# Expert tiles in pairs, and reciprocals by logarithm and exponential, in layer 0 of a four-layer model

## Chip, cores and metric

The program runs on one core of a Trainium2 chip, in fp32 throughout. The metric is the device time of one execution in microseconds (us); of several executions the median is given.

## What is computed

Four layers, each a token mixer and a feed-forward part. Only layer 0 is touched by the change. Its input is 8 batches of 512 tokens with 256 channels. Its mixer is a recurrence over the tokens of a batch, and its feed-forward part is a mixture of 16 experts, four of them for each token:

```python
# mixer: recurrence over time t for each batch and channel
p = maximum(pp, u + kk); e1 = exp(pp - p); e2 = exp(u + kk - p)
y = (e1 * aa + e2 * vv) / (e1 * bb + e2)
...
x = x + sigmoid(r) * y
kk = square(relu(h2s @ Wck)); x = x + sigmoid(h2s @ Wcr) * (kk @ Wcv)

# feed-forward: top 4 of 16 experts
scores = sigmoid(x @ gate_w.T); idx = top_k(scores + gate_b, 4)
h = silu(gate) * up          # gate, up = split(x @ w13_e.T)
y = y + c_e[:, None] * (h @ w2_e.T)
```

## The kernel before

The kernel is written engine by engine. Each of the five engines has its own program, in the order in which it is written, and the engines wait for one another by semaphores. An instruction that waits holds back all that stands behind it on its engine. SyncE (SP) only issues DMAs.

Layer 0 has three stages, one behind the other with a barrier between: `layer0_project`, `layer0_experts` and `layer0_mix`.

**The expert stage** (`layer0_experts`, line 666 on). The tokens have been sorted by expert into 159 tiles of 128 rows, in DRAM (`sorted0_scratch`). For each tile j TensorE does four groups of work, each into one bank of a ring of six PSUM banks: `turn_sorted` (two transposes), `up` (two matmuls of 256 columns, the expert's weights picked by a register), `turn_hidden` (one transpose) and `down` (one matmul of 256 columns). They are staggered: at step s the engine does `turn_sorted(s+2)`, `up(s+1)`, `turn_hidden(s)`, `down(s-1)`. ScalarE follows with `sorted_columns`, `silu`, `hidden_columns` and `y_rows`, one for each group. VectorE does one multiply for each tile, `hide(j)` (L812).

VectorE's main work in the stage is another: the recurrence of the mixer, 512 time steps of five small dependent instructions (L791, L795, L801, L803, L805) cut into 1024 half steps. A `hide(j)` is put behind half step `HIDE_FROM + HIDE_EVERY * j`, so from 20 on and every 6.3 half steps. In the first part of the stage the routing of the later batches stands between the half steps too.

SP brings the tiles in and takes the results out, four tiles to a DMA of 512 KB, with two buffers each (`sorted_in`, `y_out`). Its program is one list:

```python
for g in range(LOADS0 + 2):
    if g < LOADS0:
        if g >= 2:
            sp.wait_ge(*side.when_filled("sorted", tiles0_of(g - 2)[-1]))
        ...
        sp.dma_start(sorted_in[g % 2] ...)          # L754, load g
    if g >= 2:
        sp.wait_ge(*side.when_freed("down", tiles0_of(g - 2)[-1]))
        sp.dma_start(io.y0_scratch ..., y_out[g % 2])  # L760, store g-2
```

So load g+1 stands in the queue behind store g-2, which waits until ScalarE has copied the last result (`y_rows`, L870) of load g-2.

**The mixing stage** (`layer0_mix`, line 883 on) takes the batches one after another. `values(i)` on VectorE forms the mixer's output y from the recurrence: reciprocals of 1 + q and of bonus + q, each 128x1024 (L1072, L1078), a product with q shifted by a token (L1075), a scan (L1081), and three elementwise operations (L1089, L1093, L1096). ScalarE prepares both sums in `read_q` (L1171), which reads q with a stride. TensorE then, for a batch i: `up(i)` first half, `turn_y(i+1)`, `up(i)` second half, `receptance(i)`, `turn_hn(i+1)`, `down(i)` (L988). VectorE, in its turn i: `finish(i-1)`, `new_rows(i+1)` (L1105), `measure(i+1)`, `values(i+2)`, `combine(i-1)`. ScalarE squares the first half of the up product, does `read_q(i+2)`, normalises rows of the next batch (L1181), squares the second half, then `gate_rows` and `columns`.

Of the kernel before, what the change touches and what calls it, by code (L numbers as in the profile page):

```python
# [13 lines left out]

# [10 lines left out]
P = 128  # L25
# [632 lines left out]
HIDE_FROM, HIDE_EVERY = 20, (63, 10)  # L658
COUNT_BEHIND = 1
# [6 lines left out]
def layer0_experts(nc, io, keep):  # L666

    with ExitStack() as stack:
# [4 lines left out]
        sortedT = [room.sb(f"sortedT{n}", KD, P) for n in range(2)]  # L673
        silu_g = [room.sb(f"silu_g{n}", INTER0) for n in range(2)]
        hidden = [room.sb(f"hidden{n}", INTER0) for n in range(2)]
        hiddenT = [room.sb(f"hiddenT{n}", P) for n in range(2)]
# [14 lines left out]
        @block.tensor  # L691
        def _(pe):

            def turn_sorted(j):
                pe.wait_ge(sorted_landed[(j // PER_LOAD0) % 2], ONE + DMA * (j // PER_LOAD0 // 2 + 1))
                ps = side.take("sorted", j)
                pe.wait_ge(*side.bank_free("sorted", j))
                for k in range(KD):
                    last = nc.tensor.transpose(ps[:, k * P:(k + 1) * P],
                                               sorted_in[(j // PER_LOAD0) % 2][:, j % PER_LOAD0, k * P:(k + 1) * P], ident[:])  # L700
                last.then_inc(side.filled("sorted", j), 1)

            def up(j, e):
                pe.wait_ge(*side.when_freed("sorted", j))
                ps = side.take("up", j)
                pe.wait_ge(*side.bank_free("up", j))
                for k in range(KD):
                    w = w_expert[:, bass.ds(e, 1), k * UP:(k + 1) * UP].rearrange("p a d -> p (a d)")
                    last = nc.tensor.matmul(ps[:, 0:UP], sortedT[j % 2][:, k, :], w, start=(k == 0), stop=(k == KD - 1))  # L709
                last.then_inc(side.filled("up", j), 1)  # L710

            def turn_hidden(j):
                pe.wait_ge(*side.when_freed("up", j))
                ps = side.take("hidden", j)
                pe.wait_ge(*side.bank_free("hidden", j))
                nc.tensor.transpose(ps[:, 0:P], hidden[j % 2][:], ident[:]).then_inc(side.filled("hidden", j), 1)

            def down(j, e):
                pe.wait_ge(*side.when_freed("hidden", j))
                ps = side.take("down", j)  # L720
                pe.wait_ge(*side.bank_free("down", j))
                w = w_expert[:, bass.ds(e, 1), KD * UP:KD * UP + D].rearrange("p a d -> p (a d)")
                nc.tensor.matmul(ps[:, 0:D], hiddenT[j % 2][:], w, start=True, stop=True).then_inc(side.filled("down", j), 1)

            for loaded in keep.expert_in:
                pe.wait_ge(loaded, 2 * DMA)
            expert = {}
            for s in range(-2, TILES0 + 1):
                if 0 <= s + 2 < TILES0:
                    if s + 2 == LIST_AT[1]:  # L730
                        pe.wait_ge(routing.experts_ready, ONE + 1)
                    expert[s + 2] = pe.value_load(keep.expert_int[0:1, s + 2:s + 3], min_val=0, max_val=EXPERTS0 - 1)
# [33 lines left out]
        def _(pool):  # L766
# [4 lines left out]
            for t in range(first, NT):  # L771
                for n in range(TOP0):
                    pool.wait_ge(*side.when_filled("up", behind * (TOP0 * (t - first) + n) // scatters))
# [5 lines left out]
        def _(dve):  # L779
# [28 lines left out]
            def hide(j):  # L808
                dve.wait_ge(silu_ready, ONE + j + 1)
                if j >= 2:  # L810
                    dve.wait_ge(*side.when_filled("hidden", j - 2))
                nc.vector.tensor_tensor(hidden[j % 2][:], silu_g[j % 2][:], side.bank("up", j)[:, INTER0:UP],  # L812
                                        ALU.mult).then_inc(side.freed("up", j), 1)

            halves, tiles = iter(range(2 * T)), iter(range(TILES0))
# [7 lines left out]
            due = {HIDE_FROM + HIDE_EVERY[0] * j // HIDE_EVERY[1] for j in range(TILES0)}  # L823
            assert len(due) == TILES0
# [19 lines left out]
        def _(act):  # L844

            def sorted_columns(j):
                act.wait_ge(*side.when_filled("sorted", j))
                if j >= 2:
                    act.wait_ge(*side.when_filled("up", j - 2))
                nc.scalar.copy(sortedT[j % 2][:].rearrange("p k c -> p (k c)"),  # L850
                               side.bank("sorted", j)[:, 0:D]).then_inc(side.freed("sorted", j), 1)

            def silu(j):
                act.wait_ge(*side.when_filled("up", j))
                if j >= 2:
                    act.wait_ge(*side.when_freed("up", j - 2))
                nc.scalar.activation(silu_g[j % 2][:], side.bank("up", j)[:, 0:INTER0], ACT.Silu).then_inc(silu_ready, 1)

            def hidden_columns(j):
                act.wait_ge(*side.when_filled("hidden", j))  # L860
                if j >= 2:
                    act.wait_ge(*side.when_filled("down", j - 2))
                nc.scalar.copy(hiddenT[j % 2][:], side.bank("hidden", j)[:, 0:P]).then_inc(side.freed("hidden", j), 1)

            def y_rows(j):
                g = j // PER_LOAD0
                act.wait_ge(*side.when_filled("down", j))
                if j % PER_LOAD0 == 0 and g >= 2:
                    act.wait_ge(y_stored[g % 2], ONE + DMA * (g // 2))
                nc.scalar.copy(y_out[g % 2][:, j % PER_LOAD0, :], side.bank("down", j)[:, 0:D]).then_inc(side.freed("down", j), 1)  # L870

            for s in range(-2, TILES0 + 1):
                if 0 <= s + 2 < TILES0:
                    sorted_columns(s + 2)
                if 0 <= s + 1 < TILES0:
                    silu(s + 1)
                if 0 <= s < TILES0:
                    hidden_columns(s)
                if 0 <= s - 1 < TILES0:
# [3 lines left out]
def layer0_mix(nc, io, keep):  # L883


    FF = 4 * D
    NF = FF // P
    with ExitStack() as stack:
# [7 lines left out]
        ones = room.sb("ones", 1)  # L896
# [4 lines left out]
        den = room.sb("den", KD, T)  # L901
# [3498 lines left out]
```

## Time and profile before

| | |
|---|---|
| median of 3 runs | 3397.14 us (3392.01 to 3397.51) |
| the profiled execution, its own time | 3399.43 us |
| span of the profile | 3397.7 us |
| expert stage, from its first transpose to the first DMA of the mixing stage | 220.6 to 543.9 us |
| mixing stage, from its first DMA to the last combine | 543.9 to 872.2 us |
| TensorE, VectorE, ScalarE, GpSimd busy over the span | 89%, 62%, 41%, 41% |

The profile is of one execution. Times in it are from the start of the span. Engines are PE (TensorE matmul), PEld (its weight load), DVE (VectorE), ACT (ScalarE), POOL (GpSimd) and SP (SyncE; SPq are the DMAs that it issues). An entry in square brackets is the time for which the engine stood idle before the instruction, and what ended it. Each fp32 matmul stands in the profile as two records.

### The profile page before, as it was taken

Reading aid. Unit: us, or ns where it says so; the run is one execution under the profiler, and the core shown is the slowest. Engines: PE = TensorE matmul, PEld = TensorE weight load, DVE = VectorE, ACT = ScalarE, POOL = GpSimd, SP = SyncE. Lnnn points to the kernel's source line nnn. Section 1 sums busy time; section 2 is a strip of 40 time slices with the busy share of each in tenths; the row PEclk is TensorE's granted clock in tenths of the full one; section 3 lists DMA queues with packets and bytes.
Section 4 is the critical chain, followed back from the end, with each engine's and each line's share of the span. In section 5 each row is a group of like instructions: output and inputs, shape, how many; then the busy total and the mean of one; then the engine's idle time right before and its main releaser. Section 6 shows DMA issues by size and latency. Waiting matters only on the chain. (4 is left out here: it accounts for less than half of the span.)

```text
span 3397.7 us, 46461 instructions
## 1 busy us (share of the span) xinstructions
PE 3025.7 (89%) x14629; PEld 1833.1 (54%) x14629; DVE 2115.2 (62%) x6568; ACT 1397.8 (41%) x3126; POOL 1391.7 (41%) x981
## 2 busy tenths in 40 slices
PE   7869995999599997999999999689999668999998
PEld 4447773666355554555555545465666445555554
DVE  4659998996444524566666654522223477888886
ACT  4435664544266661344444433122332333334331
POOL 1437000556154541122222211143005599999992
PEclk9889997999799998999999997799999879999998
DMA  5667543332300001000000000312222200000000
GB/s 180 238 227 233 164 150 106 113 115 80 131 1 1 1 1 44 7 20 1 19 20 19 19 13 13 134 65 83 88 86 89 86 0 7 7 7 7 7 7 13
DMA packets 138188, 221.08 MB, mean 65 GB/s; under 512 B 12896, under 2 KB 106336, under 8 KB 137184
## 3 DMA queue, kind: packets, MB, share of 16 engines
q1 hardware_dynamic: 99136, 146.92, 13.1%
q0 software_dynamic: 18432, 50.36, 4.7%
q10 hardware_dynamic: 20384, 20.84, 1.8%
q8 instruction: 126, 2.06, 0.3%
q14 instruction: 110, 0.90, 0.1%
HBM read 107.45 MB, written 110.62 MB: 64 GB/s over the span
## 5 line engine op out<-in xcount | busy, mean ns | idle before, releaser
L2322 DVE CUSTOM_DVE_ANT_0 a_ps_s<-a_ps_s,a_hide_row,a_fmax 128x384 f32<-128x384 f32 (+3 forms) x512 | 248.7, 554 | 111.5 <-PE a_ps_s L2026 111.5
L3615 POOL TENSOR_TENSOR c_prod<-c_q,c_k 128x2048 f32<-128x2048 f32 x64 | 287.0, 4510 | 36.5 <-DVE c_y L3675 22.4
L3615 POOL TENSOR_TENSOR c_prod<-c_att,c_v 128x2048 f32<-128x2048 f32 x64 | 286.8, 4507 | 17.8 <-DVE c_y L3675 17.8
L2234 POOL TENSOR_SCALAR_AFFINE_SELECT a_probs<-a_probs 128x512 f32<-128x512 f32 x128 | 79.9, 636 | 478.1 <-ACT a_probs L2511 478.1
L1527 POOL TENSOR_TENSOR a_probs<-a_probs,a_causal 128x512 f32<-128x512 f32 (+1 forms) x96 | 157.6, 1651 | 203.1 <-ACT a_probs L1756 203.1
L1756 ACT ACTIVATE a_probs<-a_ps_s 128x512 f32<-128x512 f32 (+1 forms) x384 | 171.1, 536 | 112.1 <-PE a_ps_s L1396 112.1
L3449 PE MATMUL c_side<-c_w_e,c_h2T 128*128 128x512 f32 x448 | 213.2, 634 | 0.8 <-DVEq L3822 0.8
L2511 ACT ACTIVATE a_probs<-a_ps_s 128x512 f32<-128x512 f32 (+1 forms) x384 | 171.6, 534 | 74.4 <-PE a_ps_s L2048 73.5
L709 PE MATMUL p_side<-pe_w_expert,p_sortedT 128*128 x636 | 176.5, 401 | 0.0
L2899 POOL DMA_INDIRECT b_rows<-y_scratch,b_slot_int x64 | 63.2, 987 | 239.4 <-issue 239.4
L3675 DVE TENSOR_REDUCE c_att<-c_prod 128x128 f32<-128x2048 f32 x64 | 143.5, 2278 | 22.6 <-POOL c_prod L3615 22.4
L3449 PEld LDWEIGHTS c_side<-c_w_e,c_h2T 128*128 128x128 f32 x448 | 91.1, 206 | 111.9 <-issue 109.1
L3675 DVE TENSOR_REDUCE c_y<-c_prod 128x128 f32<-128x2048 f32 x64 | 143.5, 2280 | 12.0 <-POOL c_prod L3615 8.0
L1051 POOL DMA_INDIRECT k_rows<-y_scratch,k_slot_int x128 | 130.8, 1022 | 38.0 <-issue 38.0
L2026 PE MATMUL a_ps_s<-a_kT,a_q_plain 16*128 16x384 f32 (+3 forms) x1024 | 138.3, 479 | 2.4 <-DVE a_q_slots L2322 1.0
L2768 PE MATMUL b_side<-b_w_expert,b_sortedT 128*128 x284 | 135.3, 599 | 0.3 <-ACT b_sortedT L3150 0.3
L111 POOL TENSOR_TENSOR p_ln_var_eps<-p_ln_moments,all_eps 128x4 f32<-128x4 f32 x8 | 8.2, 1022 | 309.0 <-DVE p_ln_moments L105 309.0
L801 DVE RECIPROCAL p_bounded<-p_grown 128x16 f32<-128x16 f32 x512 | 128.3, 251 | 0.0
L3034 DVE TENSOR_TENSOR b_hidden<-b_silu_g,b_side 128x256 f32<-128x256 f32 x71 | 29.8, 421 | 158.1 <-ACT b_silu_g L3157 158.1
L988 PE MATMUL p_side<-p_w_cv,p_kk 128*128 128x256 f32 x512 | 115.9, 388 | 12.4 <-ACT p_kk L1201 12.4
L1958 PE MATMUL a_side<-a_w_fold_v,a_hT 128*128 128x512 f32 x256 | 125.0, 611 | 0.0
L1958 PE MATMUL a_side<-a_w_fold_k,a_hT 128*128 128x512 f32 x256 | 124.6, 614 | 0.0
(508 smaller groups left out, 7267.6 us busy)
## 6 DMA issues: line engine op xcount, KB each, us to landing
p_sorted_in<-sorted_scratch SPq DMA_DIRECT2D x39, 512.0 KB, 5.0
y_scratch<-p_y_out SPq DMA_DIRECT2D x39, 512.0 KB
sorted_scratch<-all_zero ACTq DMA_DIRECT2D x1, 12160.0 KB, 60.4
sorted_scratch<-all_zero SPq DMA_DIRECT2D x1, 9088.0 KB, 30.0
b_sorted_in<-sorted_scratch SPq DMA_DIRECT2D x17, 512.0 KB, 4.6
y_scratch<-b_y_out SPq DMA_DIRECT2D x17, 512.0 KB, 3.2
sorted_scratch<-all_zero ACTq DMA_DIRECT2D x1, 8192.0 KB, 38.0
all_x_res<-x SPq DMA_DIRECT2D x8, 512.0 KB, 5.4
```

The costliest lines, as they stand in the source:

```text
L709: last = nc.tensor.matmul(ps[:, 0:UP], sortedT[j % 2][:, k, :], w, start=(k == 0), stop=(k == KD - 1))
L1051: nc.gpsimd.indirect_dma_start(rows[:, own_rows(i, n, t), :], None, io.y0_scratch, bass.IndirectOffsetOnAxis(ap=keep.slot_int[:, n, TT * i ...
L1527: nc.gpsimd.tensor_tensor(lead, lead, allowed, ALU.mult).then_inc(masked, 1)
L1756: nc.scalar.activation(probs[g % 2][:, j, T * part:T * part + PART_LEN[part]], ps_s[:, j, 0:PART_LEN[part]], ACT.Square, scale=HD ** -0.5) ...
L1958: last = nc.tensor.matmul(ps, hT[i % 2][:, k, t * P:(t + 1) * P], w[:, k, 2 * pair * D:2 * (pair + 1) * D], start=(k == 0), stop=(k == KD ...
L2026: last = nc.tensor.matmul(ps_s[:, j, at:at + (t + 1) * P], q_plain[u % 2][at_rows, t * P:(t + 1) * P], kT[at_rows, g, 0:(t + 1) * P], star ...
L2322: last = nc.vector.tensor_tensor_reduce(out=there, in0=there, in1=hide_row[:, (TT - 1 - t) * P:], scale=HD ** -0.5, scalar=fmax[i % 2][:, ...
L2511: nc.scalar.activation(probs[:, j, T * part:T * part + PART_LEN[part]], ps_s[:, j, 0:PART_LEN[part]], ACT.Exp, scale=HD ** -0.5).then_inc( ...
L2768: last = nc.tensor.matmul(ps, sortedT[j % 2][:, k, :], w, start=(k == 0), stop=(k == KD - 1))
L3449: last = nc.tensor.matmul(ps, h2T[:, a, t * P:(t + 1) * P], w_e[:, a, 2 * pair * D:2 * (pair + 1) * D], start=(a == 0), stop=(a == KD - 1))
L3615: nc.gpsimd.tensor_tensor(out, left[:, heads].broadcast_to([P, HALF, HEADS, HD]), right.broadcast_to([P, HALF, HEADS, HD]), ALU.mult).then ...
L3675: nc.vector.tensor_reduce((y if kind else att)[:, t, there], prod[n % QUEUE][:].rearrange("p (h d) -> p h d", d=HD), AX.X, ALU.add).then_i ...
```

## The change

In the expert stage the unit of work becomes a pair of tiles: 80 pairs, with buffers and instructions of twice the width, one semaphore wait for a pair, and the same stagger, now counted in pairs. The matmuls are the same in number and shape; VectorE and ScalarE do one instruction where they did two. `hide(p)` comes behind half step 16 and then every 12.6. The count of the routing on TensorE comes behind step 0 instead of 1. The DMAs keep their size of four tiles and their order on SP.

In the mixing stage the two reciprocals of VectorE go. ScalarE copies q into a flat buffer and forms rough reciprocals as exp(-ln(small*(q + c)) + ln(small)); VectorE refines them by a Newton step, in eight instructions where it had four. `read_q` moves: batch i+3 is read at the end of turn i, behind `columns(i+1)`, beside `down(i)`; only batch 2 is still read between the squares.

```diff
-HIDE_FROM, HIDE_EVERY = 20, (63, 10)
-COUNT_BEHIND = 1
+HIDE_FROM, HIDE_EVERY = 16, (126, 10)
+COUNT_BEHIND = 0
+PAIRS0 = -(-TILES0 // 2)
+def pair0(p):
+    return range(2 * p, min(2 * p + 2, TILES0))
...
+            def turn_sorted(p):
+                g = pair0(p)[0] // PER_LOAD0
+                pe.wait_ge(sorted_landed[g % 2], ONE + DMA * (g // 2 + 1))
...
+                for n, j in enumerate(pair0(p)):
+                    for k in range(KD):
+                        last = nc.tensor.transpose(ps[:, n * D + k * P:n * D + (k + 1) * P],
+                                                   sorted_in[g % 2][:, j % PER_LOAD0, k * P:(k + 1) * P], ident[:])
+                last.then_inc(side.filled("sorted", p), 1)
...
-            for s in range(-2, TILES0 + 1):
+            for s in range(-2, PAIRS0 + 1):
...
                     turn_sorted(s + 2)
-                if 0 <= s + 1 < TILES0:
-                    up(s + 1, expert[s + 1])
-                if 0 <= s < TILES0:
+                if 0 <= s + 1 < PAIRS0:
+                    up(s + 1)
+                if 0 <= s < PAIRS0:
                     turn_hidden(s)
-                if 0 <= s - 1 < TILES0:
-                    down(s - 1, expert.pop(s - 1))
+                if 0 <= s - 1 < PAIRS0:
+                    down(s - 1)
...
-                        sp.wait_ge(*side.when_filled("sorted", tiles0_of(g - 2)[-1]))
+                        sp.wait_ge(*side.when_filled("sorted", tiles0_of(g - 2)[-1] // 2))
...
-                    sp.wait_ge(*side.when_freed("down", done[-1]))
+                    sp.wait_ge(*side.when_freed("down", done[-1] // 2))
...
+            def hide(p):
+                dve.wait_ge(silu_ready, ONE + p + 1)
...
+                nc.vector.tensor_tensor(hidden[p % 2][:, 0:n, :], silu_g[p % 2][:, 0:n, :], ups,
+                                        ALU.mult).then_inc(side.freed("up", p), 1)
...
             def values(i):
-                dve.wait_ge(q_read, ONE + 2 * i + 1)
+                at = CHAIN * i
+                dve.wait_ge(rough_ready, ONE + 2 * i + 1)
+                for k in range(KD):
+                    last = nc.vector.scalar_tensor_tensor(out=near_inv[:, k, :], in0=q_flat[:, k, 0:T], scalar=1.0,
+                                                          in1=inv[:, k, :], op0=ALU.add, op1=ALU.mult)
...
+                    last = nc.vector.scalar_tensor_tensor(out=near_den[:, k, :], in0=q_flat[:, k, 0:T],
+                                                          scalar=bonus[:, k:k + 1], in1=den[:, k, :],
+                                                          op0=ALU.add, op1=ALU.mult)
...
+                nc.vector.scalar_tensor_tensor(out=near_inv[:], in0=near_inv[:], scalar=-2.0, in1=inv[:],
+                                               op0=ALU.add, op1=ALU.mult).then_inc(chain, 1)
+                nc.vector.scalar_tensor_tensor(out=near_den[:], in0=near_den[:], scalar=-2.0, in1=den[:],
+                                               op0=ALU.add, op1=ALU.mult).then_inc(chain, 1)
+                for k in range(KD):
+                    last = nc.vector.scalar_tensor_tensor(out=near_inv[:, k, :], in0=near_inv[:, k, :], scalar=-1.0,
+                                                          in1=q_flat[:, k, 1:T + 1], op0=ALU.mult, op1=ALU.mult)
...
-                nc.vector.reciprocal(inv[:], inv[:]).then_inc(chain, 1)
-                    last = nc.vector.tensor_tensor(inv[:, k, :], inv[:, k, :], q_at(i, k, 1), ALU.mult)
-                nc.vector.reciprocal(den[:], den[:]).then_inc(chain, 1)
...
             def read_q(i):
                 act.wait_ge(y_ready, ONE + i)
+                for k in range(KD):
+                    last = nc.scalar.copy(q_flat[:, k, :], q_at(i, k, 0))
+                last.then_inc(q_read, 1)
+                nc.scalar.activation(inv[:], q_flat[:, :, 0:T], ACT.Ln, scale=SMALL,
+                                     bias=small[:, 0:1]).then_inc(logs_ready, 1)
+                for k in range(KD):
+                    last = nc.scalar.activation(den[:, k, :], q_flat[:, k, 0:T], ACT.Ln, scale=SMALL,
+                                                bias=small_bonus[:, k:k + 1])
+                for n, out in enumerate((inv, den)):
+                    nc.scalar.activation(out[:], out[:], ACT.Exp, scale=-1.0, bias=log_small[:, 0:1]).then_inc(rough_ready, 1)
...
                 squares(i, 0, NF // 2)
-                if i + 2 < B:
-                    read_q(i + 2)
+                if i == 0:
+                    read_q(2)
...
                 if i + 1 < B:
                     columns(i + 1)
+                if i + 3 < B:
+                    read_q(i + 3)
```

## Rows read from the trace of the kernel before

**Rows 1.** Windows: busy us of PE, PEld, DVE, ACT, POOL; granted clock; DMA share; GB/s.
```profile
400.00:500.00 100.00, 98.29 (x499) 73.64 (x498) 100.00 (x927) 61.79 (x222) 0.00 (x0) 1.00 0.48 147
700.00:740.00 40.00, 38.33 (x142) 25.29 (x141) 39.16 (x52) 21.47 (x32) 21.21 (x22) 1.00 0.34 106
```

**Rows 2.** Waits of the SP queue, 225 to 545 us: total, times, longest.
```profile
SPq L760 <- ACT p_y_out L870: 269.2, 40, 17.8
```

**Rows 3.** Timeline of ACT at 403 us.
```profile
403.39 0.37 ACT L870 COPY p_y_out<-p_side 128x256 f32<-128x256 f32 x1
```

**Rows 4.** Timeline of the SP queue: start, duration of the issue; loads 23 and 39.
```profile
404.19 0.52 SPq L754 DMA_DIRECT2D p_sorted_in<-sorted_scratch  x1
...
520.45 0.51 SPq L754 DMA_DIRECT2D p_sorted_in<-sorted_scratch  x1
```

**Rows 5.** The tile p_sorted_in: from issue of a load to landing, all 40 loads.
```profile
DMA to landing us min/median/max: 4.2/5.0/6.2
```

**Rows 6.** Timeline of PE, expert stage, 402 to 413 us.
```profile
402.73 0.62 PE L723 MATMUL p_side<-pe_w_expert,p_hiddenT 128*128 x2
...
405.18 0.39 PE L699 MATMUL p_side<-all_ident,p_sorted_in 128*128 128x128 f32 x2
...
406.49 0.60 PE L723 MATMUL p_side<-pe_w_expert,p_hiddenT 128*128 x2
406.93 0.38 PE L699 MATMUL p_side<-all_ident,p_sorted_in 128*128 128x128 f32 x2
...
412.30 0.41 PE L699 MATMUL p_side<-all_ident,p_sorted_in 128*128 128x128 f32 x2
```

**Rows 7.** Timeline of PE, mixing stage: the down products of turns 1, 3 and 6.
```profile
642.68 14.08 PE L988 MATMUL p_side<-p_w_cv,p_kk 128*128 128x256 f32 x64 [0.84 <-ACT p_kk L1201]
...
712.06 14.08 PE L988 MATMUL p_side<-p_w_cv,p_kk 128*128 128x256 f32 x64 [1.67 <-ACT p_kk L1201]
...
816.53 15.77 PE L988 MATMUL p_side<-p_w_cv,p_kk 128*128 128x256 f32 x64 [2.10 <-ACT p_kk L1201]
```

**Rows 8.** Timeline of DVE, mixing stage: new_rows of turn 1, and parts of values.
```profile
630.34 1.29 DVE L1105 TENSOR_TENSOR p_x<-p_side,p_xn 128x512 f32<-128x512 f32 x2 [0.63 <-PE p_side L944]
...
641.27 2.01 DVE L1075 TENSOR_TENSOR p_inv<-p_inv,k_scan 128x512 f32<-128x512 f32 x2
...
651.97 1.41 DVE L1089 SCALAR_TENSOR_TENSOR p_y<-p_v_sb,p_bonus,p_total 128x512 f32<-128x512 f32 x2
653.42 1.23 DVE L1093 TENSOR_TENSOR p_y<-p_y,p_den 128x1024 f32<-128x1024 f32 x1
```

**Rows 9.** Instruction groups by form, whole span: count | busy us, mean ns | idle before.
```profile
L1078 DVE RECIPROCAL p_den<-p_den 128x1024 f32<-128x1024 f32 x8 | 52.4, 6547 | 0.0
...
L812 DVE TENSOR_TENSOR p_hidden<-p_silu_g,p_side 128x128 f32<-128x128 f32 x159 | 44.5, 280 | 0.9 <-issue 0.4 <-PE p_side L699 0.2 <-ACT p_silu_g L857 0.2
...
L3034 DVE TENSOR_TENSOR b_hidden<-b_silu_g,b_side 128x256 f32<-128x256 f32 x71 | 29.8, 421 | 158.1 <-ACT b_silu_g L3157 158.1
...
L2503 ACT COPY a_yT<-a_ps_y 128x512 f32<-128x512 f32 x32 | 19.0, 594 | 94.1 <-PE a_ps_y L2062 94.1
...
L1171 ACT ACTIVATE p_inv<-k_scan,p_ones 128x512 f32<-128x512 f32 x16 | 17.8, 1160 | 23.4 <-DVE p_y L1096 23.4
```

**Rows 10.** Timeline of PE early in the expert stage, after a short and a long idle.
```profile
243.02 0.33 PE L716 MATMUL p_side<-all_ident,p_hidden 128*128 128x128 f32 x1 [0.94 <-DVE p_hidden L812]
...
244.25 1.11 PE L709 MATMUL p_side<-pe_w_expert,p_sortedT 128*128 x4
247.59 0.48 PE L716 MATMUL p_side<-all_ident,p_hidden 128*128 128x128 f32 x1 [2.23 <-DVE p_hidden L812]
...
249.23 1.71 PE L709 MATMUL p_side<-pe_w_expert,p_sortedT 128*128 x4
```

**Rows 11.** Groups by form, 0 to 1000 us: a table load of ScalarE in the first stage.
```profile
L562 ACT ACT_TABLE_LOAD x8 | 10.3, 1283 | 0.1
```

**Rows 12.** Timeline of ACT, mixing stage: the first square behind the down product.
```profile
727.98 0.60 ACT L1205 ACTIVATE p_kk<-p_side 128x512 f32<-128x512 f32 x1 [13.36 <-PE p_side L965]
```

More of the change, by code:

```diff
@@ L692, in _ @@
         def _(pe):
[L694 to L723, printed above, removed]
+            def turn_sorted(p):
+                g = pair0(p)[0] // PER_LOAD0
+                pe.wait_ge(sorted_landed[g % 2], ONE + DMA * (g // 2 + 1))
+                ps = side.take("sorted", p)
+                pe.wait_ge(*side.bank_free("sorted", p))
+                for n, j in enumerate(pair0(p)):
[3 more added lines that the diff above has]
+                last.then_inc(side.filled("sorted", p), 1)
@@ new lines, in up @@
+            def up(p):
+                pe.wait_ge(*side.when_freed("sorted", p))
+                ps = side.take("up", p)
+                pe.wait_ge(*side.bank_free("up", p))
+                for n, j in enumerate(pair0(p)):
+                    for k in range(KD):
+                        w = w_expert[:, bass.ds(expert[j], 1), k * UP:(k + 1) * UP].rearrange("p a d -> p (a d)")
+                        last = nc.tensor.matmul(ps[:, n * UP:(n + 1) * UP], sortedT[p % 2][:, n, k, :], w,
+                                                start=(k == 0), stop=(k == KD - 1))
+                last.then_inc(side.filled("up", p), 1)
@@ new lines, in turn_hidden, with down @@
+            def turn_hidden(p):
+                pe.wait_ge(*side.when_freed("up", p))
+                ps = side.take("hidden", p)
+                pe.wait_ge(*side.bank_free("hidden", p))
+                for n in range(len(pair0(p))):
+                    last = nc.tensor.transpose(ps[:, n * P:(n + 1) * P], hidden[p % 2][:, n, :], ident[:])
+                last.then_inc(side.filled("hidden", p), 1)
+            def down(p):
+                pe.wait_ge(*side.when_freed("hidden", p))
+                ps = side.take("down", p)
+                pe.wait_ge(*side.bank_free("down", p))
+                for n, j in enumerate(pair0(p)):
+                    w = w_expert[:, bass.ds(expert.pop(j), 1), KD * UP:KD * UP + D].rearrange("p a d -> p (a d)")
+                    last = nc.tensor.matmul(ps[:, n * D:(n + 1) * D], hiddenT[p % 2][:, n, :], w, start=True, stop=True)
+                last.then_inc(side.filled("down", p), 1)
@@ L859, in hidden_columns, with sorted_columns @@
[L859 to L868, printed above, removed]
+            def sorted_columns(p):
+                act.wait_ge(*side.when_filled("sorted", p))
+                if p >= 2:
+                    act.wait_ge(*side.when_filled("up", p - 2))
+                n = len(pair0(p))
+                nc.scalar.copy(sortedT[p % 2][:].rearrange("p n k c -> p (n k c)")[:, 0:n * D],
+                               side.bank("sorted", p)[:, 0:n * D]).then_inc(side.freed("sorted", p), 1)
@@ L869, in y_rows @@
+            def y_rows(p):
+                first, n = pair0(p)[0], len(pair0(p))
+                g, at = divmod(first, PER_LOAD0)
+                act.wait_ge(*side.when_filled("down", p))
+                if at == 0 and g >= 2:
                     act.wait_ge(y_stored[g % 2], ONE + DMA * (g // 2))
-                nc.scalar.copy(y_out[g % 2][:, j % PER_LOAD0, :], side.bank("down", j)[:, 0:D]).then_inc(side.freed("down", j), 1)
-            for s in range(-2, TILES0 + 1):
-                if 0 <= s + 2 < TILES0:
+                nc.scalar.copy(y_out[g % 2][:, at:at + n, :].rearrange("p n d -> p (n d)"),
+                               side.bank("down", p)[:, 0:n * D]).then_inc(side.freed("down", p), 1)
@@ L1080, in values @@
-                for k in range(KD):
-                    last = nc.vector.tensor_tensor_scan(total[:, k, 1:T + 1], v_sb[:, k, :], inv[:, k, :], 0.0,
+                    last = nc.vector.tensor_tensor_scan(total[:, k, 1:T + 1], v_sb[:, k, :], near_inv[:, k, :], 0.0,
                                                         ALU.add, ALU.mult)
                 last.then_inc(chain, 1)
-                dve.wait_ge(chain, ONE + CHAIN * i + 4)
+                dve.wait_ge(chain, ONE + at + 6)
                 if i:
```

126 lines of the change are left out of this document (73 added, 53 removed).

## Prediction

> **What bounds the kernel now.** The change touches two stages, so I read each by itself, and the shares over the span last of all.
>
> In the expert stage I first read the windows. From 400 to 500 us VectorE is busy without a gap, and TensorE for 98.29 of 100 us [rows 1]. VectorE carries the recurrence and sets the pace; TensorE is level with it. So whatever holds TensorE back for more than a few tenths of a us in a tile also stops VectorE, because `hide` waits for silu, and silu for `up`.
>
> Next I read the DMA queue, since it feeds TensorE. In all 40 stores SP stood waiting for `y_rows` of ScalarE, 269.2 us in total [rows 2]. The next load stands behind that store. The row for load 23 shows it: the copy of the last result starts at 403.39 and takes 0.37 [rows 3], and the load is issued at 404.19 [rows 4], 0.43 after the copy's end. A load lands 4.2 to 6.2 us after its issue, 5.0 in the median [rows 5]: here at about 409.2. TensorE turns its first tile at 412.30 [rows 6]. The margin is 3.1 us, and nothing shows it as a wait. It is this hidden margin that the argument rests on. Its length is counted in steps: between the `down` product that frees the store (402.73) and the transpose that needs the load (412.30) TensorE has five other tiles to turn, 9.57 us [rows 6].
>
> In the mixing stage the windows show two nearly full engines: VectorE 39.16 of 40 us, TensorE 38.33 [rows 1]. TensorE's timeline gives the room below: in a turn it stands idle only ahead of `down`, for 1.67 us in turn 3 [rows 7]. The same group in turn 1 waits only 0.84 [rows 7]; there VectorE's `new_rows` was itself waiting for TensorE [rows 8], so VectorE was not late. With VectorE quite free a turn would gain 1.67 - 0.84 = 0.83 us, and no more, since the rest is the chain from the turned y over the norms and squares to `down`.
>
> **The expert stage after the change.** The stagger stays, but a step is now two tiles. The load of tiles for pairs 2g+4 and 2g+5 stands behind the store that waits for `down` of pair 2g-1. That product is the last group of step 2g. The load is needed by `turn_sorted` of pair 2g+4, the first group of step 2g+2. Between lies one step, two tiles, where five tiles lay before. The buffers have not grown with the step.
>
> One step costs TensorE twice what a tile costs: from `turn_sorted` to `down` 1.31 us for a tile (405.18 to 406.49), so 2.62; `down` itself 0.44 (406.49 to 406.93), so 0.88 [rows 6]. A step is 3.50, about the same two tiles as before. The loop from one late load to the next is then, with each term for two tiles:
>
> - from landing to the start of `down`: 2.62 [rows 6];
> - from the start of `down` to the copy: 0.66 for one tile (402.73 to 403.39 [rows 3, 6]) and 0.44 for the second: 1.10;
> - `y_rows` of 128x512: 0.59, by the same copy elsewhere [rows 9];
> - end of the copy to issue of the load: 0.43 [rows 3, 4];
> - issue to landing: 5.0 [rows 5].
>
> That is 9.74 us for two pairs. Before, a load came every (520.45 - 404.19) / 16 = 7.27 us [rows 4]. TensorE works 7.0 of the 9.74 and waits 2.74. VectorE can't use the wait: `hide` of the pair behind the late load waits for its silu, and the half steps stand behind `hide` in order.
>
> The clock comes on top. After an idle of 2.23 us the next groups, from `turn_hidden` to the end of a tile's `up`, took 3.35 us (247.59 to 250.94); after one of 0.94 they took 2.34 [rows 10]. So the fall to the lower level cost 1.01. In the mixing stage 64 matmuls took 15.77 after an idle of 2.10, and 14.08 after 1.67 [rows 7]: 1.69. The bounds of this term are thus 0 and 1.69 for a load. I take the 1.01, as these are the groups that stand behind the late load, at two loads of three: of the idles of 1.67, 2.10 and 2.23 two were followed by a fall. That is 0.67, and the loop 10.41. The page "TensorE: Matmul & The Clock Gate" of the Trainium skill, section "HAM oscillation — how this bites in real kernels", describes this pattern, a wait for a DMA in every turn of a loop and a lower clock after each; by its rule the fall would come every time, and the loop would be 10.75.
>
> How many loads are late: the first three come while routing stands between the half steps and a `hide` comes seldom; from load 4 on the half steps run bare. That leaves 35 intervals up to load 39. The stage's start and its last steps stay within a us, as the last `hide` stands as many half steps before the end as it did, within four. Sum: 35 x (10.41 - 7.27) = +110 us. With the bounds of the landing, 4.2 and 6.2, it would be -28 or +42 against this; the mean of 35 loads should lie nearer to their median than to either end, so I allow 10.
>
> What the pairs save is small beside it. 159 multiplies of 0.280 become 80 of 0.421 [rows 9]: at most 10.8 us of VectorE, which now has idle time anyway. ScalarE's fewer copies are worth nothing, as it is busy 62 of 100 us [rows 1]. The earlier routing count I cost at nothing: it lies in the first 25 us of the stage, where TensorE waits for `hide` [rows 10]; if that cover were gone it would move the stage by its two matmuls, some 2 us.
>
> **The mixing stage after the change.** VectorE loses two reciprocals of 6.55 [rows 9] and the product of 2.0 [rows 8]: 15.1 us a batch. It gains three pairs of 128x512, 1.41 each, and two operations of 128x1024, 1.23 each [rows 8] (the second kind by a tensor_tensor of the same size; a third more would add 0.8): 6.7. Net 8.4 us less of some 34.7. That is not worth 8.4, since TensorE's own work is level with it: 0.83 a turn, for the five turns 2 to 6 in which VectorE was late: 4 us.
>
> ScalarE gains: two strided copies of 1.16 (they replace four such reads), logarithms and exponentials over 4096 columns in all, by 0.594 for 512 [rows 9], 4.75; and a table load of 1.28 [rows 11] for each change of function, two of them in the block: 9.6 us together, and one more when the sigmoid comes back. They stand where ScalarE idled for 13.36 us beside `down` [rows 12], so I cost them at nothing; if y of batch i+2 came late, the part that overlaps would delay the squares, at most 9.6 us once. The page "ScalarE: Activation LUTs", section "Table sets: the hidden batching unit", has ln and exp in one set; by that the block has one load and is 1.28 shorter, 1 us less at the start of the stage, where the block is not hidden, and the sum 3504. At that start VectorE's 8.4 less and ScalarE's 5.0 more (9.6 for the old four reads of 1.16) stand on one chain, and TensorE's first `up` waits for ScalarE; I take nothing for it. Bounds for the stage: -18, if every idle ahead of `down` and the slow products vanished, and +10, one block exposed.
>
> **The sum.** 3399.43 + 110 - 4 = 3505 us, by the profiled execution's own time, which is 2.3 above the median of the runs.
>
> **The rivals.**
>
> - *The clock never falls.* A wait of 2.74 is only somewhat longer than the 1.67 that left it alone. 35 x (9.74 - 7.27) = +86, less 4: 3482.
> - *The clock stays at the lower level through the stage.* Against it, TensorE still works 7 of 10 us. Its 3.50 on the loop would double: 13.24 for two pairs, +209, less 4: 3604.
> - *The load is in time and the kernel is not slower.* The place is `turn_sorted` of every other step. It decides at a landing of 3.50 - 0.22 - 0.59 - 0.43 = 2.26 us after issue or less (0.22 is the 0.66 less a tile's 0.44); the fastest of 40 took 4.2 [rows 5]. Then VectorE sets the pace again, with up to 10.8 saved, and 4 in the mixing stage: 3385 to 3395.
> - *The mixing stage pays.* If TensorE were not level with VectorE, 6 turns x 8.4 = -50: 3459. Against it stands 1.67 of idle in a turn.
> - *ScalarE's longer block holds the squares.* 9.6 less the old 4.6 in each of five turns, +25: 3534. Against it stands the idle of 13.36.
>
> **How the numbers follow.** The late load with a clock that falls in part: 60 in 100. Late load, no fall: 20. Lower clock throughout: 6. In time: 4. Mixing stage pays: 4. ScalarE's block: 6. The range goes from 3455 (no fall, landings 0.5 faster, 17 us, and a few us more from mixing) to 3560 (the full 1.69 at each load, 3541, and slower landings). By 0.2%, about what a measurement of this kernel can tell from no change, all cases but one are slower: 95, 2, 3.
>
> **What would show it.** The SP queue: loads of the expert stage some 10.4 us apart instead of 7.3, still 0.4 behind a store. TensorE: idle of about 2.7 us ahead of every second `turn_sorted`, ended by the DMA into `sorted_in`, some 95 us in all. VectorE: idle ahead of `hide`, ended by silu, busy about 70 of 100 us where it was 100. The barrier to the mixing stage near 654 us instead of 544. In the mixing stage a turn of about 33.9 us, with TensorE's idle ahead of `down` near 0.84, and VectorE no longer full. I would be wrong if the transposes show no wait for the DMA, if the loads are issued ahead of their stores, or if VectorE turns out not to stop.

## The result and the profile after

| | median us | runs | ratio to before, 95% interval |
|---|---|---|---|
| before | 3395.09 (3392.01 to 3397.51) | 4 | |
| the changed kernel | 3512.80 (3508.23 to 3520.15) | 4 | 1.0351 [1.0338, 1.0363] |

The change costs 118 us. The profiled execution of the changed kernel took 3520.15 us; its span is 3518.4, 120.7 more than the span before. Two marks place the difference. The mixing stage issues its first DMA at 659.51 us, where it did so at 543.93: the expert stage accounts for 115.6. From that DMA to the first instruction of VectorE in the next stage it was 331.82 us and is 333.84: the mixing stage adds 2.0. The remaining 3 us are less than the spread of the four runs. Lines are those of the changed kernel: the store is L775, the load L769, `turn_sorted` L707, `up` L718, `down` L736, `hide` L829, `y_rows` L893; in the mixing stage `down` is L1018.

The windows of the changed kernel, at the stretches of [rows 1], the second shifted with the stage; the columns are the same:

```profile
400.00:500.00 100.00, 73.34 (x345) 60.54 (x345) 71.49 (x641) 34.11 (x77) 0.00 (x0) 0.90 0.35 106
815.00:855.00 40.00, 37.99 (x143) 25.95 (x142) 26.91 (x46) 25.84 (x39) 20.46 (x20) 0.96 0.30 93
```

In the expert stage neither engine is full any more: VectorE fell from 100 to 71 of 100 us, TensorE from 98 to 73. In the mixing stage VectorE fell from 39 to 27 of 40, and TensorE stayed at 38.

The SP queue answers to [rows 4]: load 4, three loads in the middle with one store, and load 39, the last.

```profile
261.05 0.53 SPq L769 DMA_DIRECT2D p_sorted_in<-sorted_scratch  x1
...
400.38 0.51 SPq L769 DMA_DIRECT2D p_sorted_in<-sorted_scratch  x1
410.73 0.36 SPq L775 DMA_DIRECT2D y_scratch<-p_y_out  x1
411.14 0.51 SPq L769 DMA_DIRECT2D p_sorted_in<-sorted_scratch  x1
...
420.37 0.51 SPq L769 DMA_DIRECT2D p_sorted_in<-sorted_scratch  x1
...
635.53 0.51 SPq L769 DMA_DIRECT2D p_sorted_in<-sorted_scratch  x1
```

A load still follows its store by 0.4 us. From load 4 to load 39 there are 35 intervals: (635.53 - 261.05) / 35 = 10.70 us. Before, the same two loads were issued at 264.31 and 520.45: 7.32 apart.

The waits from 225 to 660 us (total, times, longest) show who pays, the first row to set beside [rows 2]:

```profile
SPq L775 <- ACT p_y_out L893: 395.4, 40, 21.7
...
DVE p_hidden L829 <- ACT p_silu_g L877: 119.0, 39, 4.9
...
PE p_side L707 <- DMA p_sorted_in<-sorted_scratch: 102.8, 36, 3.8
```

TensorE waits for the landing at 36 loads, 102.8 us in all; before there was no such wait. Behind it VectorE waits for silu at 39 multiplies, 119.0 us in all. TensorE's timeline, to set beside [rows 6], holds two loads in a row:

```profile
405.12 1.11 PE L707 MATMUL p_side<-all_ident,p_sorted_in 128*128 128x128 f32 x4 [2.54 <-DMA p_sorted_in<-sorted_scratch]
406.03 2.97 PE L718 MATMUL p_side<-pe_w_expert,p_sortedT 128*128 x8
...
409.06 1.03 PE L736 MATMUL p_side<-pe_w_expert,p_hiddenT 128*128 x4
...
415.85 0.66 PE L707 MATMUL p_side<-all_ident,p_sorted_in 128*128 128x128 f32 x4 [2.52 <-DMA p_sorted_in<-sorted_scratch]
416.35 1.89 PE L718 MATMUL p_side<-pe_w_expert,p_sortedT 128*128 x8
...
418.29 1.03 PE L736 MATMUL p_side<-pe_w_expert,p_hiddenT 128*128 x4
```

Both waits are 2.5 us long. After the second, TensorE goes on at full clock, and `down` starts 418.29 - 415.85 = 2.44 us behind the landing. After the first, the same matmuls take longer, and it is 409.06 - 405.12 = 3.94: the granted clock is 0.50, the lower of its two levels, from 405.2 to 408.0, and 1.00 from 416 to 419. ScalarE behind the second load, and then VectorE behind the first:

```profile
419.36 0.58 ACT L893 COPY p_y_out<-p_side 128x512 f32<-128x512 f32 x1 [0.44 <-PE p_side L736]
```

```profile
409.45 0.42 DVE L829 TENSOR_TENSOR p_hidden<-p_silu_g,p_side 128x256 f32<-128x256 f32 x1 [3.48 <-ACT p_silu_g L877]
```

And the landing, to set beside [rows 5], over the 40 loads:

```profile
DMA to landing us min/median/max: 4.0/5.0/6.0
```

In the mixing stage the length of a turn has not changed. TensorE's `down` in turns 1, 2 and 6, beside [rows 7]:

```profile
760.69 14.08 PE L1018 MATMUL p_side<-p_w_cv,p_kk 128*128 128x256 f32 x64 [1.69 <-ACT p_kk L1259]
795.39 14.08 PE L1018 MATMUL p_side<-p_w_cv,p_kk 128*128 128x256 f32 x64 [1.69 <-ACT p_kk L1259]
...
935.79 14.08 PE L1018 MATMUL p_side<-p_w_cv,p_kk 128*128 128x256 f32 x64 [1.27 <-ACT p_kk L1259]
```

A turn is 795.39 - 760.69 = 34.70 us, where it was 34.69 (712.06 [rows 7] less 677.37 for the turn ahead). The idle ahead of `down` is 1.69 us, in turn 1 too, although VectorE now has 13 of 40 us free. Something else has taken VectorE's place. The groups of GpSimd show it: the small norm operations of the mixing stage, in the kernel before, and then in the changed one (count | busy us, mean ns | idle before).

```profile
L114 POOL TENSOR_TENSOR p_ln_rstd<-p_ln_var_eps,all_neg_half 128x4 f32<-128x4 f32 x8 | 8.4, 1056 | 0.6
L111 POOL TENSOR_TENSOR p_ln_var_eps<-p_ln_moments,all_eps 128x4 f32<-128x4 f32 x8 | 8.2, 1022 | 309.0 <-DVE p_ln_moments L105 309.0
...
L1043 POOL TENSOR_TENSOR p_neg_mean<-all_zero,p_neg_mean 128x4 f32<-128x4 f32 x8 | 1.8, 229 | 0.6
L1041 POOL TENSOR_TENSOR p_neg_mean<-p_ln_moments,p_ln_rstd 128x4 f32<-128x4 f32 x8 | 1.7, 207 | 0.6
```

```profile
L115 POOL TENSOR_TENSOR p_ln_rstd<-p_ln_var_eps,all_neg_half 128x4 f32<-128x4 f32 x8 | 10.4, 1301 | 0.6
L112 POOL TENSOR_TENSOR p_ln_var_eps<-p_ln_moments,all_eps 128x4 f32<-128x4 f32 x8 | 8.2, 1021 | 411.4 <-DVE p_ln_moments L106 411.4
L1073 POOL TENSOR_TENSOR p_neg_mean<-all_zero,p_neg_mean 128x4 f32<-128x4 f32 x8 | 4.1, 518 | 0.6
L1071 POOL TENSOR_TENSOR p_neg_mean<-p_ln_moments,p_ln_rstd 128x4 f32<-128x4 f32 x8 | 2.5, 315 | 0.6
```

Three of the four operations grew, by 245, 289 and 108 ns in the mean, 0.64 us together. The chain of four took 2.70 us in a turn before (703.20 to 705.90) and takes 3.53 in turn 2 after (785.69 to 789.22), 0.83 more. That is just what `new_rows` gained: it began 1.57 us behind the start of the transposes that feed it (699.73 - 698.16 in the turn before), and now begins 0.74 behind it (782.21 - 781.47). TensorE's `down` hangs on this chain: the norms release ScalarE's normalisation, the squares stand behind it, and `down` behind the squares.

### The profile page after: what moved, and what is told of

Same layout as the page of the kernel before. It is cut to its first block and busy times, and to the rows that moved or that the text cites. A ratio compares the mean times of both kernels' runs of the same rounds, so it can differ in the third digit from the quotient of the medians.

```text
span 3518.4 us, 45520 instructions
## 1 busy us (share of the span) xinstructions
PE 3052.0 (87%) x14629; PEld 1873.1 (53%) x14629; DVE 2046.0 (58%) x6523; ACT 1406.1 (40%) x2856; POOL 1401.4 (40%) x981
## 5 line engine op out<-in xcount | busy, mean ns | idle before, releaser
L718 PE MATMUL p_side<-pe_w_expert,p_sortedT 128*128 x636 | 181.8, 438 | 0.0
L707 PE MATMUL p_side<-all_ident,p_sorted_in 128*128 128x128 f32 x318 | 59.1, 316 | 112.2 <-DMA p_sorted_in<-sorted_scratch 111.1
L718 PEld LDWEIGHTS p_side<-pe_w_expert,p_sortedT 128*128 128x128 f32 x636 | 137.2, 227 | 20.3
L1018 PE MATMUL p_side<-p_w_cv,p_kk 128*128 128x256 f32 x512 | 115.9, 388 | 13.6 <-ACT p_kk L1259 13.6
```

The costliest lines, as they stand in the source:

```text
L718: last = nc.tensor.matmul(ps[:, n * UP:(n + 1) * UP], sortedT[p % 2][:, n, k, :], w, start=(k == 0), stop=(k == KD - 1))
```

## The experiments

Two questions stand. Is the late load the whole of the 118 us, and is its place in the queue the cause? And why does the mixing stage give nothing back? Each ratio below is against runs of the kernel before on the same chip, whose median was 3396.8 to 3398.4 us.

**The expert stage alone.** The changed kernel with the old mixing stage: `layer0_mix` is that of before.

> The expert stage in pairs, the mixing stage as before. Theory (the load is late because it stands behind a store that now frees one step ahead of its need): the whole loss is here, the expert stage takes some 438 us where it took 323, loads come 10.7 us apart, and the kernel is 113 to 118 us slower than before, about 3510. Rival (the mixing part costs a good share of the loss): clearly less than 113.

Measured: 3510.2 us, ratio 1.0331 [1.0316, 1.0347]. The loads are 10.50 us apart from load 4 to load 39. The change of the expert stage is the loss, nearly all of it.

**The mixing stage alone.** The kernel before with the new `layer0_mix`.

> The mixing stage changed, the expert stage as before. By the trace of the changed kernel, whose mixing stage took 333.8 us from its first DMA to the first instruction of the next stage where it took 331.8: 2 us slower, within 0.2% of before. By the prediction's sum (0.83 us saved in each of five turns): 4 us faster. If GpSimd's four small operations on the norm are slowed by VectorE's new operations (3.5 us instead of 2.7 in the changed kernel), that shows here too, and TensorE's idle ahead of the down product stays at 1.7 us.

Measured: 3401.06 us, ratio 1.0009 [1.0000, 1.0019]. The mixing stage took 332.61 us, against 331.82 before. Like for like it is some 2.5 us longer: this profile holds one slow `down` of 15.77 us, in turn 0, and that of before holds two, in turns 0 and 6, at 1.69 us each. TensorE's idle ahead of `down` is 1.69 us in five turns, and GpSimd's operations take 1302, 517 and 315 ns as in the changed kernel. So the missing gain has nothing to do with the pairs.

**The load ahead of the store.** The changed kernel, with each store one place later in SP's list, so that the load no longer stands behind it:

```diff
-            for g in range(LOADS0 + 2):
+            for g in range(LOADS0 + 3):
...
-                if g >= 2:
-                    done = tiles0_of(g - 2)
+                if g >= 3:
+                    done = tiles0_of(g - 3)
```

The buffer and the semaphore of the store follow with `(g - 3) % 2`.

> The changed kernel, with each load issued one place earlier on SP, ahead of the store that it stood behind; the pairs stay. Theory: the load is issued when the transposes free its buffer, some three steps (10 us) ahead of its need, so 5 us of landing are hidden; no wait for the DMA is left, the stage takes 320 to 325 us again and the kernel 3390 to 3402. Rival (pairs as such make a longer chain from hide to the next hide, and the load only shows what is late anyway): above 3450.

Measured: 3396.55 us, ratio 0.9991 [0.9982, 1.0000]. The windows and two loads of this kernel:

```profile
400.00:500.00 100.00, 92.82 (x501) 77.82 (x500) 100.00 (x904) 49.40 (x112) 0.00 (x0) 1.00 0.49 148
```

```profile
409.61 0.51 SPq L769 DMA_DIRECT2D p_sorted_in<-sorted_scratch  x1
...
417.02 0.51 SPq L769 DMA_DIRECT2D p_sorted_in<-sorted_scratch  x1
```

VectorE is full again, the granted clock is back at 1.00, and TensorE has 7 of 100 us to spare where it had under 2 [rows 1]. The pairs, the wide buffers and the stagger are untouched; only two DMAs changed places. The expert stage now ends at 539.91, 4 us earlier than before. That is what the change of this stage is worth with the load in time; how much of it the pairs, the earlier `hide` and the earlier routing count give each isn't shown. After the first load, one load is still waited for, 3.66 us at 355.05. SP holds that one back by itself, for 7.7 us, until GpSimd's scatter of the second list of tiles has landed.

**Single tiles with a late load.** The counter-test on the kernel before: nothing is paired, but each store waits for a `down` three tiles later, so that the load comes two tiles ahead of its need.

```diff
-                    sp.wait_ge(*side.when_freed("down", done[-1]))
+                    sp.wait_ge(*side.when_freed("down", min(done[-1] + 3, TILES0 - 1)))
```

> The kernel before, in single tiles, but each store waits for the result of three tiles later than it needs, so that the load behind it has two tiles of lead instead of five. Theory: the lead alone makes the loss: the loop is 2 x 1.75 + 0.22 + 0.37 + 0.43 + 5.0 = 9.5 us for four tiles, up to 10.5 with the clock's fall, where it was 7.3; 77 to 112 us slower, 3472 to 3507. Rival (it is the pairs): no change, 3395.

Measured: 3518.99 us, ratio 1.0349 [1.0333, 1.0365], above the 3507 that was forecast as the most. Loads 4 to 39 are 10.57 us apart, which makes 35 x (10.57 - 7.32) = 114; besides, load 4 is issued at 276.39, 12.1 later than before, as the first loads are late here too. The waits look the same as with pairs:

```profile
400.86 0.50 PE L699 MATMUL p_side<-all_ident,p_sorted_in 128*128 128x128 f32 x2 [2.47 <-DMA p_sorted_in<-sorted_scratch]
401.15 1.97 PE L709 MATMUL p_side<-pe_w_expert,p_sortedT 128*128 x4
```

A lead of two tiles costs the same with single tiles as with pairs. The loss belongs to the lead, not to the width of the instructions.

**A busy wait.** To measure the clock's share, the changed kernel with eight matmuls of 128 columns, whose products nothing reads, ahead of the first transpose of a late load:

```diff
+                if 6 <= s and s % 2 == 0 and s + 2 < PAIRS0:
+                    if s == 6:
+                        pe.wait_ge(routing.counts_read, ONE + 1)
+                    for _ in range(8):
+                        nc.tensor.matmul(ps_totals[:, 0:P], ident[:], ident[:], start=True, stop=True)
```

> The changed kernel with eight more matmuls of 128 columns on TensorE ahead of the first transpose of each late load (every second step from 6 on), products of the identity that nothing reads. They fill most of the wait of about 2.5 us, so TensorE does not stand idle for long; no data path is shorter. If the granted clock falls because of that idle, and the fall is what separates the measured loop of 10.70 us from the sum of its terms without it (9.74), the falls go, the loop is 9.6 to 9.8 us, and the kernel is about 35 x 1.0 = 35 us faster than the changed kernel: 3476 to 3486. If the loop of 10.70 comes from the landing or another term, or the clock falls whatever TensorE does in the wait, the time stays at 3510 or above.

Measured: 3478.53 us, ratio 1.0239 [1.0223, 1.0255], 34 us less than the changed kernel. TensorE at two loads, and the first and the last load of the 35 intervals:

```profile
408.51 1.95 PE L747 MATMUL p_ps_totals<-all_ident 128*128 128x128 f32 x16
411.74 0.66 PE L707 MATMUL p_side<-all_ident,p_sorted_in 128*128 128x128 f32 x4 [1.28 <-DMA p_sorted_in<-sorted_scratch]
412.23 1.89 PE L718 MATMUL p_side<-pe_w_expert,p_sortedT 128*128 x8
...
421.05 0.66 PE L707 MATMUL p_side<-all_ident,p_sorted_in 128*128 128x128 f32 x4 [0.81 <-DMA p_sorted_in<-sorted_scratch]
421.54 1.89 PE L718 MATMUL p_side<-pe_w_expert,p_sortedT 128*128 x8
```

```profile
261.12 0.51 SPq L774 DMA_DIRECT2D p_sorted_in<-sorted_scratch  x1
...
604.68 1.43 SPq L774 DMA_DIRECT2D p_sorted_in<-sorted_scratch  x1
```

The loop is (604.68 - 261.12) / 35 = 9.82 us. The idle is cut to 0.5 to 1.7 us between 400 and 600 us, two of all 36 loads are followed by a lower clock instead of 22, and the granted clock from 400 to 600 us is 1.00. The rest of the loss, 83 us by the medians, is the wait itself. So some 34 of the 118 us were the clock: 34 by the medians, and 35 x (10.70 - 9.82) = 31 by the loops of the two profiles.

**A wait that takes VectorE off GpSimd's chain.** The kernel of the mixing stage alone, and one line more: VectorE refines the reciprocals of batch i+2 only when GpSimd has done the norms of batch i+1.

```diff
                 if i + 2 < B:
+                    dve.wait_ge(shift_ready, ONE + i + 2)
                     values(i + 2)
```

> The expert stage of before, the mixing stage of the change, and one more wait: VectorE begins the refinement for batch i+2 only when GpSimd has finished the small norm operations of batch i+1. Theory: the 0.83 us a turn that new_rows gains is lost again on GpSimd, whose small operations run slower beside VectorE's products from on-chip memory (1301 for 1056 ns, 518 for 229, 315 for 207). Then these go back to their old durations, the idle of TensorE ahead of down goes from 1.69 to about 0.85 us in turns 2 to 6, and the kernel is 4 to 6 us faster than the same without the wait (3401): 3395 to 3397. Rival: these operations are slower for a reason of their own, or another chain sets the 1.69; then the idle stays at 1.69 and the time at 3401 or a little above, as the wait delays VectorE.

Measured: 3394.23 us, ratio 0.9997 [0.9988, 1.0006]. GpSimd's groups, and `down` in turn 2:

```profile
L115 POOL TENSOR_TENSOR p_ln_rstd<-p_ln_var_eps,all_neg_half 128x4 f32<-128x4 f32 x8 | 8.4, 1055 | 0.6
...
L1050 POOL TENSOR_TENSOR p_neg_mean<-all_zero,p_neg_mean 128x4 f32<-128x4 f32 x8 | 1.8, 229 | 0.6
L1048 POOL TENSOR_TENSOR p_neg_mean<-p_ln_moments,p_ln_rstd 128x4 f32<-128x4 f32 x8 | 1.7, 207 | 0.6
```

```profile
678.81 14.08 PE L995 MATMUL p_side<-p_w_cv,p_kk 128*128 128x256 f32 x64 [0.85 <-ACT p_kk L1237]
```

The three operations have their old durations, the idle is 0.84 to 0.85 in turns 1 to 5, and the mixing stage takes 328.49 us, 4.1 less than without the wait. Both profiles hold one slow `down`, so the 4.1 is like for like. Against the kernel before the run shows no difference that can be measured: of the 3.3 us by which this stage is shorter than that of before, 1.7 are the second slow `down` of that profile.

**Both mends together.** The load ahead of the store, and the wait on VectorE, in the changed kernel.

> The changed kernel with both mends: the load of tiles stands one place ahead of the store that held it, and VectorE begins the refinement for batch i+2 only behind GpSimd's norm operations of batch i+1. If the loads ahead of the stores give 3396.5 (as measured alone) and the wait gives 4 to 6 us in the mixing stage, 3391 to 3393, faster than before (3398) by 0.15 to 0.2%. If the wait gives nothing, 3396 to 3398.

Measured: 3388.39 us, ratio 0.9976 [0.9967, 0.9985]. This is faster than the kernel before, by 0.24%, and a little below the 3391 that was forecast as the least.

**The addition moved as well.** One GpSimd operation had stayed at 1.02 us through all of these, the first of the four (`p_ln_var_eps`), in the kernel before too. VectorE's addition to the residual starts right beside it. On top of both mends, that addition (`keep_rows`, cut out of `measure`) goes behind `values`:

```diff
                 if i + 2 < B:
                     dve.wait_ge(shift_ready, ONE + i + 2)
                     values(i + 2)
+                if i + 1 < B:
+                    keep_rows(i + 1)
```

> The changed kernel with both mends as before, and in the mixing stage one more step moved: VectorE adds the new rows to the residual (128x1024, two operands in on-chip memory) behind the refinement for the next batch, where it stood right behind the moments, beside GpSimd's first norm operation. That operation takes 1021 ns on 8 times in this stage and 200 to 261 ns in every later stage, for the same shape. Theory: the addition holds it, as the refinement held the three others. Then it falls to 0.2 us, the chain on GpSimd from 2.7 to 1.9 us, the idle of TensorE ahead of down from 0.84 to near 0.05 us in turns 1 to 5, and the kernel is some 4 us faster than with both mends (3388): 3383 to 3386. Rival: the operation is slow here for a reason of its own, such as standing first after 9 us of idle; then it stays at 1.0 us and the time at 3388. Second rival: another group, ScalarE's squares, sets the 0.84; then the operation is faster and the idle remains. The page SBUF — State Buffer of the Trainium skill, section Who interferes with whom, states that a VectorE instruction with two operands in this memory contends with a GpSimd instruction that reads it; by that rule the first theory holds.

Measured: 3383.67 us, ratio 0.9964 [0.9951, 0.9978], the fastest kernel of this study. The first norm operation in turn 2, and `down` in turns 2 and 3:

```profile
661.91 0.19 POOL L112 TENSOR_TENSOR p_ln_var_eps<-p_ln_moments,all_eps 128x4 f32<-128x4 f32 x1 [8.66 <-DVE p_ln_moments L106]
```

```profile
669.96 14.08 PE L1018 MATMUL p_side<-p_w_cv,p_kk 128*128 128x256 f32 x64
702.99 14.08 PE L1018 MATMUL p_side<-p_w_cv,p_kk 128*128 128x256 f32 x64
```

1.02 us became 0.19 in six of the eight batches, TensorE no longer stands idle ahead of `down` in turns 1 to 5, and a turn is 33.03 us where it was 34.69. The mixing stage takes 323.78 us, 8.0 less than before; 1.7 of that is a second slow product [rows 7], which the profile of before has and this one has not. The page "SBUF — State Buffer" of the Trainium skill, section "Who interferes with whom", states that a VectorE instruction with two inputs in SBUF, the on-chip memory that all these operands lie in, contends with a GpSimd instruction that reads SBUF, and that the ports which the two engines share are an exclusive lock. The trace agrees for this operation: in the changed kernel the operation started at 785.69 and ended at 786.70, just behind the end of the addition at 786.64, and without the addition beside it it takes 0.19. The three other operations grew by 0.11 to 0.29 us in the mean, less than any of the instructions beside them lasts (0.7 to 1.2); which stretch of each stood still isn't shown.

## Why the prediction was right, and where it was not

3505 us were predicted and 3512.8 measured, inside the range. The mechanism and its place were the predicted ones; two terms of the sum were not. Part of the nearness is luck. The forecast of +106 was added to the profiled execution's own 3399.43, which is 4.3 above the median of 3395.09; the medians differ by 118. Of the 12 us that were missing, 5.6 lie in the expert stage and 6.0 in the mixing stage.

**The lead of the load.** Right. The transposes wait for the DMA at 36 loads, 102.8 us where some 95 were forecast, the loads stay behind their stores, and VectorE stops at `hide` (71 busy of 100, forecast 70). Moving only the load (3396.55) takes the loss away; making only the load late (3518.99) brings it back with single tiles.

**The loop without the clock.** Forecast 9.74. Of the 35 intervals 14 had no lower clock; their mean is 9.69. The terms in the rows at 415.85 us, against the forecast: landing to `down` 2.44 for 2.62; `down` to the copy 419.36 - 418.29 = 1.07 for 1.10; the copy 0.58 for 0.59; copy to load 420.37 - 419.94 = 0.43 for 0.43; landing 5.0 for 5.0. The terms of single tiles, doubled, were good to 0.2 us.

**The clock.** Mis-sized. It fell in 21 of the 35 intervals, where two of three were forecast. But a fall cost 1.69 us (intervals of 11.37 against 9.69) and not 1.01. The term is 21 / 35 x 1.69 = 1.01 us a load instead of 0.67. The low price came from groups up to the end of one tile's `up`; at a late load the lower clock lasts through the transposes and `up` of two tiles, as in the rows at 405.12. The 1.69 of the slow product [rows 7] stood in the prediction, as a bound. By the page "TensorE: Matmul & The Clock Gate" of the Trainium skill, section "HAM oscillation — how this bites in real kernels", a loop that waits for a DMA in every turn has the clock fall in each of them. The trace agrees in part: waits of 2.54 and 2.52 us, 10.7 us apart, had one fall between them. The idle is the cause: filled with work, the falls went from 22 to 2, and 34 us came back.

**The sum of the stage.** 35 x 3.14 = 110 was forecast. Measured it is 35 x (10.70 - 7.32) = 118, less 3.3 us by which load 4 is issued earlier, and the last step: 115.6.

**The mixing stage.** Wrong: +2.0 us in place of -4. The step that failed is "With VectorE quite free a turn would gain 1.67 - 0.84 = 0.83 us". VectorE was freed as forecast (27 busy of 40), and `new_rows` now waits for TensorE in every turn. But the step priced VectorE's new instructions by their length alone. They read two operands from on-chip memory (SBUF) and run while GpSimd computes the norms, and that chain grew by the same 0.83. Where the reciprocal stood, one operand was read. The two experiments in which these instructions come later gave 4.1 us in the stage, and, with the addition, 8.8 (332.61 to 328.49 and 323.78). The forecast turn of 33.9 us, with 0.84 of idle, is what the first of them shows. The other change of the stage lies at its start: the first `down` came 62.44 us after the first DMA, 60.86 before, where the prediction took nothing for ScalarE's longer block. Half of that is the idle ahead of this `down`, in the kernel before and then in the changed one:

```profile
604.79 15.77 PE L988 MATMUL p_side<-p_w_cv,p_kk 128*128 128x256 f32 x64 [2.83 <-ACT p_kk L1201]
```

```profile
721.95 15.77 PE L1018 MATMUL p_side<-p_w_cv,p_kk 128*128 128x256 f32 x64 [3.63 <-ACT p_kk L1259]
```

In turn 0 the block of batch 2 stands between the squares, and ScalarE goes from it to the next square without a gap, so it delays `down` by 0.80 us more than the old block did. Another 0.5 lies ahead of the first `up`, which starts 38.81 us after the first DMA and started at 38.31; there the normalisation of batch 0 follows the block of batch 1 without a gap. The bound of -18 for this stage doesn't come out of the rows either: all the idles ahead of `down` and the two slow products of before are 12.4 + 3.4 = 15.8 us.

**ScalarE's block.** Its price was right, and from batch 3 on, where it stands beside `down`, it stayed hidden. The block of turn 2:

```profile
799.27 2.07 ACT L1220 COPY p_q_flat<-k_scan 128x513 f32<-128x513 f32 x2
801.36 1.28 ACT L1223 ACT_TABLE_LOAD   x1
802.65 1.15 ACT L1223 ACTIVATE p_inv<-p_q_flat,p_small 128x1024 f32<-128x1024 f32 x1
803.71 1.32 ACT L1226 ACTIVATE p_den<-p_q_flat,p_small_bonus 128x512 f32<-128x512 f32 x2
805.04 1.28 ACT L1231 ACT_TABLE_LOAD   x1
...
807.40 1.13 ACT L1231 ACTIVATE p_den<-p_den,p_log_small 128x1024 f32<-128x1024 f32 x1
811.31 0.60 ACT L1263 ACTIVATE p_kk<-p_side 128x512 f32<-128x512 f32 x1 [2.78 <-PE p_side L995]
```

It runs from 799.27 to 808.53, 9.3 us against the 9.6 forecast, and ScalarE still waits 2.78 us for TensorE. The page "ScalarE: Activation LUTs" of the Trainium skill, section "Table sets: the hidden batching unit", has the logarithm and the exponential in one set. The trace does not agree: each has its load of 1.28 us here, and the prediction counted two. Which sets the loads carried isn't shown.

**The rivals.** That the clock never falls (3482) is what the busy wait made, at 3478.5. That the load is in time (3385 to 3395) is what the moved store made, 3396.5 as it stood, and 3388.4 once the mixing stage paid. The lower clock throughout and the mixing stage that pays 50 us did not come. ScalarE's block held the squares in turn 0 alone, for the 0.80 us above, where the rival had five turns and 25 us.

## What to carry to other kernels

When the unit of work grows, count each lead that is measured in units again, above all for a load that stands in a queue behind a store: a margin that no wait shows can be gone. A freed engine is worth what the next chain allows, and the new instructions can slow that chain themselves: look at what runs beside GpSimd's small operations. Give the lead back first, then judge the change: mended in both places, the same idea ended 0.24% ahead of the kernel before. The 0.36% of the last experiment holds the later addition too, which is no part of the idea; the kernel before could have it as well, and what it would gain there was not measured.

## What the runs showed of the hardware

- A wait of about 2.5 us on TensorE was followed by the lower clock in some turns and not in others, with the same groups ahead of it: at 2.54 yes, at 2.52 no. A fall cost 1.69 us, in the intervals here (11.37 against 9.69) as in the slow product before (15.77 against 14.08).
- A GpSimd operation on 128x4 took 0.19 us alone and 1.02 us beside VectorE's addition of two 128x1024 operands. It took 1.02 in the kernel before as well, unseen, since no wait shows it.
- ScalarE loaded a table for each logarithm block and for each exponential block of the mixing stage, 16 loads of 1.28 us.
